# Sink-and-window attention issued in rounds of two steps, with one projection job between the value products and the transposes

### Which function is being tuned?

```python
Q = (X @ Wq).reshape(b, t, 16, 64); K = (X @ Wk).reshape(b, t, 4, 64); V = (X @ Wv).reshape(b, t, 4, 64)
logits = einsum('bthd,bshd->bhts', Q / sqrt(64), repeat(K, 4))
P = softmax(where(causal & (sink_band | window_band), logits, -inf))
x = x + einsum('bhts,bshd->bthd', P, repeat(V, 4)).reshape(b, t, 1024) @ Wo      # X is layernorm(x)
x = x + ffn(layernorm(x))                                                        # ternary w1, gelu, layernorm, ternary w2
```

### Which lines change?

The 18 steps are issued as 9 rounds of two. In a round TensorE runs the scores of both steps, the value products of the round before the last, the round's first job (the early job), the transposes of the last round's probabilities, and then the other jobs (the late jobs). VectorE runs the late copies of the last round, both masks and maxima, the early job's copy, one pair of reciprocals for both steps, and then the lower part of the outputs. ScalarE runs all exponentials of the round, then the upper part of the outputs, then one copy of both steps' transposes. The probabilities get three buffers of two steps each, the transposes' two PSUM banks become one tensor of two slots, and the scores of the two steps lie in two halves of the same two banks. The table of jobs is laid out by rounds. The transposes of the ternary weights (T), of which two stood in the last step, all come after the last batch.

```diff
-        JOBS_AT = {0: [("Q", 4, 0), ("V", 2, 0), ("T", 2, 4), ("T", 3, 4)],
-                   1: [("O", 4, -1), ("T", 4, 4), ("T", 5, 4)],
-                   2: [("Q", 5, 0), ("T", 6, 4), ("T", 7, 4)],
...
-                   8: [("O", 7, -1), ("X", 0, 1)],
-                   9: [("X", 1, 1), ("O", 0, 0)],
-                   10: [("Q", 0, 1)],
...
-                   17: [("O", 3, 0), ("V", 1, 1), ("T", 0, 3), ("T", 1, 3)]}
+        JOBS_AT = {0: [("Q", 4, 0), ("O", 4, -1), ("V", 2, 0), ("T", 0, 4), ("T", 1, 4), ("T", 2, 4)],
+                   1: [("Q", 5, 0), ("K", 1, 0), ("V", 3, 0), ("T", 3, 4), ("T", 4, 4), ("T", 5, 4)],
+                   2: [("Q", 6, 0), ("O", 5, -1), ("T", 6, 4), ("T", 7, 4)],
+                   3: [("Q", 7, 0), ("O", 6, -1), ("X", 0, 1), ("B", 0, 4)],
+                   4: [("X", 1, 1), ("O", 7, -1), ("O", 0, 0), ("B", 1, 4)],
+                   5: [("Q", 0, 1), ("O", 1, 0), ("B", 2, 4)],
+                   6: [("Q", 1, 1), ("K", 0, 1)],
+                   7: [("S", 0, 3), ("Q", 2, 1), ("O", 2, 0), ("V", 0, 1), ("S", 1, 3)],
+                   8: [("Q", 3, 1), ("O", 3, 0), ("V", 1, 1)]}
...
 ScalarE, body:
+                    for of, batch, job in late_jobs_before(phase, b, d):
                         if job in HI_ORDER:
                             hi_part(of, batch, job)
-                    if s % 2 and has(phase, 0 if s >= 5 else -1):
-                        y_hi_part(b, s - 5)
                     if has(phase, 0):
-                        exps(b, s)
-                    if has(phase, 0 if s >= 2 else -1):
-                        pt_part(b, s - 2)
+                        exps(b, 2 * d)
+                        exps(b, 2 * d + 1)
+                    for job in early_jobs(phase, d):
+                        if job in HI_ORDER:
+                            hi_part(phase, b, job)
+                    if has(phase, 0 if d >= 2 else -1):
+                        y_hi_part(b, d - 2)
+                    if has(phase, 0 if d >= 1 else -1):
+                        pt_part(b, d - 1)
...
 VectorE:
+            def reciprocals(b, d):
+                dve.wait_ge(exp_done, at(b, STEPS, 2 + 2 * d + 2))
+                dve.wait_ge(norm_done, at(b, STEPS, 2 + 2 * d))
+                dve.tensor_scalar(row_rec[:, :, :], row_sum[:, :, :, 0], TINY, None, ALU.max).then_inc(rec_chain, 1)
+                dve.wait_ge(rec_chain, at(b, ROUNDS, d + 1))
+                dve.reciprocal(row_rec[:, :, :], row_rec[:, :, :]).then_inc(rec_ready, 1)
...
-                    if has(phase, 0 if s >= 1 else -1):
-                        reciprocals(b, s - 1)
+                    for of, batch, job in late_jobs_before(phase, b, d):
+                        lo_part(of, batch, job)
                     if has(phase, 0):
-                        mask_and_max(b, s)
-                    for of, batch, job in jobs_before(phase, b, s):
-                        lo_part(of, batch, job)
-                    if s % 2 and has(phase, 0 if s >= 5 else -1):
-                        y_lo_part(b, s - 5)
+                        mask_and_max(b, 2 * d)
+                        mask_and_max(b, 2 * d + 1)
+                    for job in early_jobs(phase, d):
+                        lo_part(phase, b, job)
+                    if has(phase, 0):
+                        reciprocals(b, d)
+                    if has(phase, 0 if d >= 2 else -1):
+                        y_lo_part(b, d - 2)
...
 GpSimd, body:
-                    if has(phase, 0 if s >= 1 else -1):
-                        normalise_probs(b, s - 1)
...
+                    if has(phase, 0):
+                        normalise_probs(b, 2 * d)
+                        normalise_probs(b, 2 * d + 1)
...
 TensorE, body:
-                for s in range(STEPS):
+                for d in range(ROUNDS):
                     if has(phase, 0):
-                        scores_of(phase, b, s)
-                    if has(phase, 0 if s >= 2 else -1):
-                        transpose_probs(b, s - 2)
...
-                    for job in jobs_of(phase, s):
+                        scores_of(phase, b, 2 * d)
+                        scores_of(phase, b, 2 * d + 1)
+                    if has(phase, 0 if d >= 2 else -1):
+                        outputs_of(phase, b, d - 2)
...
+                    for job in early_jobs(phase, d):
                         job_product(phase, b, job)
-                    if s % 2 == 0 and has(phase, 0 if s >= 4 else -1):
-                        outputs_of(phase, b, s - 4)
+                    if has(phase, 0 if d >= 1 else -1):
+                        transpose_probs(b, d - 1)
+                    for job in jobs_of(phase, d)[1:]:
+                        job_product(phase, b, job)
```

More of the change, by code:

```diff
@@ L24 @@
 PAIR = 9
+ROUNDS = STEPS // 2
 JOB_BANKS = 3
@@ L173, in layer_kernel @@
             ps_job = [psum.enter_context(nc.psum_tensor(f"ps_job{i}", [P, 512], F32)) for i in range(JOB_BANKS)]
-            ps_pt = [psum.enter_context(nc.psum_tensor(f"ps_pt{i}", [P, 512], F32)) for i in range(2)]
+            ps_pt = psum.enter_context(nc.psum_tensor("ps_pt", [P, 2, 512], F32))
             ps_y = psum.enter_context(nc.psum_tensor("ps_y", [P, 512], F32))
@@ L295, in layer_kernel @@
         MOVES = [len(pieces(t)) + len(SINKS_WITH[t]) for t in range(NQ)]
-        MOVE_AT = {2: (1, 0, ("Q", 5, 0)), 3: (2, 0, ("K", 1, 0)), 5: (3, 0, ("V", 3, 0)), 17: (0, 1, ("V", 1, 1))}
+        MOVE_AT = {0: (1, 0, ("Q", 4, 0)), 1: (2, 0, ("Q", 5, 0)), 2: (3, 0, ("V", 3, 0)), 8: (0, 1, ("V", 1, 1))}
         LAST_WRITER = (1, 4, 6, 8)
-        ORDER = [j for s in range(STEPS) for j in JOBS_AT.get(s, [])]
+        ORDER = [j for d in range(ROUNDS) for j in JOBS_AT[d]]
         HI_ORDER = [j for j in ORDER if j[0] == "X"]
@@ L317, in at, with jobs_of @@
             return b[0] * per_batch + (b[1] * per_batch + offset)
-        def jobs_of(phase, s):
-            return [j for j in JOBS_AT.get(s, []) if has(phase, j[2])]
+        def jobs_of(phase, d):
+            return [j for j in JOBS_AT[d] if has(phase, j[2])]
         def job_offset(phase, job):
@@ L325, in job_offset, with early_jobs, late_jobs_before @@
                         NEXT_JOBS - PREV_JOBS if phase in (MID, LAST) else LAST_JOBS - PREV_JOBS)
-        def jobs_before(phase, b, s):
-            if s:
-                return [(phase, b, j) for j in jobs_of(phase, s - 1)]
+        def early_jobs(phase, d):
+            return jobs_of(phase, d)[:1]
+        def late_jobs_before(phase, b, d):
+            if d:
+                return [(phase, b, j) for j in jobs_of(phase, d - 1)[1:]]
             before = {PRE: None, FIRST: PRE, MID: MID, LAST: MID, DRAIN: LAST}[phase]
-            return [(before, (b[0], b[1] - 1), j) for j in jobs_of(before, STEPS - 1)] if before is not None else []
+            return [(before, (b[0], b[1] - 1), j) for j in jobs_of(before, ROUNDS - 1)[1:]] if before is not None else []
         def hi_offset(phase, job):
@@ L429, in body @@
                           .then_inc(x_loaded, 16)
-                    if s in MOVE_AT and has(phase, MOVE_AT[s][1]):
-                        t, _, behind = MOVE_AT[s]
+                    if d in MOVE_AT and has(phase, MOVE_AT[d][1]):
+                        t, _, behind = MOVE_AT[d]
                         move_values(phase, b, t, behind)
-                    if phase == LAST and s == 8:
+                    if phase == LAST and d == 4:
                         sp.wait_ge(job_free, job_done(phase, b, "Q", 7))
@@ L506, in normalise_probs @@
                 un = Unit(u)
-                p = probs[0:un.rows, un.slot3, 0:2 * un.groups, 0:un.keys]
-                pool.wait_ge(rec_ready, at(b, STEPS, 2 + u + 1))
-                pool.tensor_tensor(p, p, row_rec[0:un.rows, un.slot2, 0:2 * un.groups].unsqueeze(2)
+                p = probs[0:un.rows, u // 2 % 3, un.slot, 0:2 * un.groups, 0:un.keys]
+                pool.wait_ge(rec_ready, at(b, ROUNDS, 1 + u // 2 + 1))
+                pool.tensor_tensor(p, p, row_rec[0:un.rows, un.slot, 0:2 * un.groups].unsqueeze(2)
                                    .to_broadcast([un.rows, 2 * un.groups, un.keys]), ALU.mult).then_inc(norm_done, 1)
             def body(phase, b):
-                for s in range(STEPS):
-                    if has(phase, 0 if s >= 1 else -1):
-                        normalise_probs(b, s - 1)
-                    if s in KEY_STEPS and has(phase, KEY_STEPS[s][2]):
-                        lay_out_keys(phase, b, *KEY_STEPS[s])
-                    if has(phase, 1) and s == POW_STEP:
+                for d in range(ROUNDS):
+                    if d in KEY_ROUNDS and has(phase, KEY_ROUNDS[d][2]):
+                        lay_out_keys(phase, b, *KEY_ROUNDS[d])
+                    if has(phase, 0):
+                        normalise_probs(b, 2 * d)
+                        normalise_probs(b, 2 * d + 1)
+                    if has(phase, 1) and d == 1:
                         power(b)
```

(99 more changed lines are left out.)

90 lines of the change are left out of this document (42 added, 48 removed).

### What does the profiler show before the change?

The page is one execution under the profiler, slowest core; times in us unless marked ns, Lnnn a source line. Parts: engine busy times, 40 slices in busy tenths (PEclk is TensorE's granted clock), DMA queues, the critical chain, the costliest instruction groups (busy, mean ns, idle before and its releaser), DMA issues.

```text
span 704.2 us, 17610 instructions
## 1 busy us (share of the span) xinstructions
PE 648.4 (92%) x4860; PEld 526.3 (75%) x4860; DVE 504.0 (72%) x2447; ACT 487.6 (69%) x1593; POOL 298.5 (42%) x340
## 2 busy tenths in 40 slices
PE   1887999999999999999999999998697999999996
PEld 0665787687777777768867876876575899999996
DVE  5583777668667766866866776568775888888884
ACT  3174767667676776766767676665534999999994
POOL 1142334234243332423423343334312878778774
PEclk9998999999999999999999999999799999999999
DMA  7024101001000100100000010015000000000000
GB/s 188 32 62 136 32 9 46 2 6 31 15 0 20 30 0 4 39 7 3 25 22 0 8 42 0 4 33 173 1 1 30 16 30 23 29 30 22 31 31 30
DMA packets 23603, 21.88 MB, mean 31 GB/s; under 512 B 4929, under 2 KB 22801, under 8 KB 23569
## 3 DMA queue, kind: packets, MB, share of 16 engines
q1 hardware_dynamic: 21664, 18.85, 8.8%
q10 hardware_dynamic: 1904, 2.62, 1.4%
HBM read 10.23 MB, written 4.19 MB: 20 GB/s over the span
## 4 chain that ended last, share of the span: by engine, by line
PE 37%; issue 36%; POOL 12%; DVE 7%; ACT 3%; SPq 2%; DMA 1%; POOLq 1%; DVEq 0%; ACTq 0%
POOL probs L509 9%; PE ps_o L1085 4%; PE ps_o L1086 4%; PE ps_z L1085 4%; PE ps_z L1086 4%; PE ps_th L1098 4%; PE ps_job L959 3%; PE ps_job L961 3%; PE ps_job L960 3%; PE ps_score L974 2%; PE ps_y L1004 2%; PE ps_pt L985 2%; POOL kb L503 2%; SPq L419 1%; DVE probs L762 1%
## 5 line engine op out<-in xcount | busy, mean ns | idle before, releaser
L584 ACT ACTIVATE probs<-probs,neg_max 120x128 f32<-120x128 f32 (+3 forms) x544 | 207.8, 383 | 134.0 <-DVE neg_max L762 133.3
L509 POOL TENSOR_TENSOR probs<-probs,row_rec 120x512 f32<-120x512 f32 (+1 forms) x144 | 134.3, 933 | 302.1 <-DVE row_rec L776 302.1
L762 DVE CUSTOM_DVE_ANT_0 probs<-ps_score,mask_block 120x128 f32<-120x128 f32 (+1 forms) x416 | 96.3, 284 | 42.0 <-issue 42.0
L974 PEld LDWEIGHTS ps_score<-kb,q 64*120 64x120 f32 (+2 forms) x1088 | 70.1, 181 | 51.2 <-issue 30.2
L974 PE MATMUL ps_score<-kb,q 64*120 64x128 f32 (+3 forms) x1088 | 96.9, 294 | 10.7 <-DVE neg_max L762 10.5
L584 ACT ACTIVATION_READ_ACCUMULATOR probs<-probs,neg_max 120x1 f32 (+2 forms) x544 | 101.6, 187 | 0.0
L532 POOL TENSOR_TENSOR hg<-hid,gain 128x1024 f32<-128x1024 f32 x32 | 77.0, 2408 | 36.3 <-ACT hid L631 36.3
L985 PE MATMUL ps_pt<-ident,probs 120*128 120x120 f32 (+3 forms) x544 | 88.2, 283 | 0.4 <-POOL probs L509 0.2
L959 PE MATMUL ps_job<-wo_hi,y_hi 128*128 128x256 f32 x256 | 79.2, 309 | 0.7
L594 ACT ACTIVATE pt<-ps_pt 128x480 f32<-128x480 f32 (+1 forms) x144 | 75.9, 527 | 0.5 <-PE ps_pt L985 0.5
L1004 PE MATMUL ps_y<-pt,v_all 128*64 128x240 f32 (+3 forms) x576 | 72.0, 371 | 4.5 <-DMA v_all<-v_all 3.0
(11 more groups left out here) (135 smaller groups left out, 1482.4 us busy)
## 6 DMA issues: line engine op xcount, KB each, us to landing
x_all<-in_L_attn_X_dram SPq DMA_DIRECT2D x8, 512.0 KB, 3.4
out_dram<-f_out SPq DMA_DIRECT2D x32, 128.0 KB, 1.7
w_raw<-in_L_ffn_w_dram SPq DMA_DIRECT2D x2, 1024.0 KB, 6.7
v_all<-v_st SPq DMA_DIRECT2D x16, 112.0 KB
st_wq<-in_L_attn_Wq_dram ACTq DMA_DIRECT2D x1, 1024.0 KB, 8.4
st_wo<-in_L_attn_Wo_dram ACTq DMA_DIRECT2D x4, 256.0 KB, 10.4
v_all<-v_st SPq DMA_DIRECT2D x16, 64.0 KB
v_all<-v_all SPq DMA_DIRECT2D x56, 4.0 KB
```

What stands on the lines that cost most here:

```text
L509: pool.tensor_tensor(p, p, row_rec[0:un.rows, un.slot2, 0:2 * un.groups].unsqueeze(2) .to_broadcast([un.rows, 2 * un.groups, un.keys]), AL ...
L584: last = act.activation(p, p, ACT.Exp, scale=-1.0, bias=neg_max[0:un.rows, un.slot2, 2 * r + g:2 * r + g + 1], accum_out=row_sum[0:un.rows ...
L762: last = dve.tensor_tensor_reduce(probs[0:un.rows, un.slot3, group, 0:un.keys], ps_score[g][0:un.rows, r * un.keys:(r + 1) * un.keys], mas ...
L974: last = pe.matmul(ps_score[g][0:un.rows, r * un.keys:(r + 1) * un.keys], query_rows(un, g, r), kb[HD * g:HD * g + HD, un.block, 0:un.keys ...
```

### What were the times without the change?

| what | value |
|---|---|
| median of 3 runs | 704.14 us (703.24 to 704.49) |
| profiled execution, its own time | 705.97 us |
| profiled execution, its span | 704.2 us |
| TensorE busy | 648.4 us (92%) |
| VectorE busy | 504.0 us (72%) |
| ScalarE busy | 487.6 us (69%) |
| GpSimd busy | 298.5 us (42%) |
| granted TensorE clock, mean | 0.985 |

### Did it help?

New time over old: 0.9758, so faster.

The kernel takes 686.53 us (median of four runs, 685.99 to 687.86) against 703.69 us before (703.1 to 704.49): 0.9758 of the time, 95% interval 0.974 to 0.9777, 17.2 us less. The forecast was 694 us.

What follows compares the result with a forecast made beforehand. TensorE was taken to bound the middle batches' attention; 1.36 (wait) + 1.1 (joints) - 1.0 (longer VectorE and ScalarE loop) = 1.5 us a batch, 10 us over seven batches, giving 694 us, range 682 to 707.

Steps and rivals of the forecast that it cites:

- TensorE's list of work: Attention of the middle batches: TensorE sets the time, 59.9 us a batch, 6.65 us for two steps.
- The wait at the first query product: Middle batches, TensorE waiting for the lower part of the transposed tokens: would go, giving back 1.36 us a batch.
- The joints: TensorE, middle batches: two 0.12 us gaps in two steps become one between scores and products, saving 1.1 us a batch.
- The longer loop of VectorE and ScalarE: Rounds 0, 1, 2 and 4: loop about 7 us against TensorE's 6.5, losing 1 us a batch.
- The last batch and the drain: End of the kernel, few jobs and all ternary-weight transposes late: taken as even, give or take 4 us.
- The strongest way to the other side: Every round's products held 0.5 us by reciprocals and lower outputs, 4.5 us a batch, about 718 us; chance of slower 0.22.

### Why was the prediction right in direction and short in size?

The main cause of the 17.2 us is that the scores of two steps are issued together: sixteen score matmuls in a row take 1.07 us from start to start where two groups of eight took 2 x 0.63 us, 1.7 us in a batch of nine rounds. With the products beside this one group, scores and products also start anew between other work only 9 times a batch instead of 18, which is worth another 1.4 us. Together TensorE's order saved 3.0 us a batch. The pairing of the scores put into the old kernel, with its old wait left in, gave 687.6 us; the whole change gave 686.5.

- **What bounds the kernel.** The prediction took TensorE's list of work as the bound of the middle batches. Right: a wait of 1.35 us a batch, removed in the old kernel by swapping two jobs, brought 1.6 us a batch and 10 us in all (693.5 us).
- **The wait at the first query product**, for VectorE's lower part of the transposed tokens, was forecast to go, for 1.36 us a batch. It went: 6.8 us from 100 to 410 us before, none after.
- **The joints** were priced at 1.1 us a batch, from a gap of 0.12 us between the weight loads of scores and transposes. This term was mis-sized. Without waits a batch fell from 58.3 to 55.3 us, 3.0 us. The prediction looked at the joint between scores and transposes and held that the matmuls themselves stay; but a group of eight score matmuls carries about 0.2 us that the second eight of a row don't pay again (1.07 - 0.63 = 0.44), and runs of scores and products, which were halved, cost about 0.16 us each. Splitting the transposes back into two groups cost only 0.3 us a batch and left the time at 687.0 us, so one group of transposes is not the gain.
- **The longer loop of VectorE and ScalarE** was forecast to lose 1.0 us a batch in rounds 0, 1, 2 and 4. It lost 1.87, in two places: 1.5 us at the value products of round 4, where VectorE's normalisation of the next batch's four token tiles at the end of round 2 had made the masks of round 3 late, and 0.35 a round earlier. The token transpose of round 4, which the prediction also named, had no such wait. The prediction also missed that the four tiles, now in a row, run beside GpSimd's work and take 2.62 us. With two of them moved to where GpSimd idles a batch took 56.23 us, 0.89 of it waits at the products, and the kernel 676.4 us.
- **The sum.** Forecast: 1.36 + 1.1 - 1.0 = 1.5 us a batch, 10 us. Measured at the full clock: 1.47 - 1.87 from the waits and 3.0 from the order, 2.6 us a batch. The low price of the joints made the sum short; the small price of the loss partly covered it.
- **The last batch and the drain** were taken as even, give or take 4 us; they were 1.4 us shorter. The first batch was 7.1 us shorter, part of it clock: 0.95 granted there before, 1.00 after. Two falls in the middle batches after, about 1.65 us each (58.85 against 57.20 us a batch), took 3.3 us back.
- **The strongest way to the other side** was that reciprocals and lower outputs, behind all eight exponentials, hold the products 0.5 us in every round, for 718 us. The products waited in two rounds of nine only, and the longer wait was due to late masks.
- **The job between products and transposes**, which gives the change half its name, is not what pays: with the job behind the transposes a batch at the full clock took 57.18 us against 57.16.

### What carries over to other kernels?

Where one engine is busy throughout, compare the starts of its groups in both orders: a small group may carry a fixed price that disappears when two of its kind are issued in one go, and that price is not seen as idle time. Try such a pairing by itself before reordering everything around it. When an elementwise engine's work is gathered into one block, look what its neighbour runs at that time.

### What had not been expected of the hardware

The same normalisation of one token tile on VectorE (128 x 256, from SBUF to SBUF) takes very different times. The line's instructions in the kernel before, then after (duration ns min/median/max):

```profile
L806 DVE TENSOR_SCALAR xn<-x_all,moments,rstd x32: 397/404/485, 10.0 to 415.8; 128x256 f32 x24, 128x256 f32<-128x256 f32 x8
```

```profile
L814 DVE TENSOR_SCALAR xn<-x_all,moments,rstd x32: 400/591/1125, 10.2 to 396.3; 128x256 f32 x24, 128x256 f32<-128x256 f32 x8
```

After, three of the four tiles of a middle batch run while GpSimd normalises probabilities and then lays out keys, and take 0.59, 1.12 and 0.73 us; the fourth, with GpSimd idle, takes 0.40. In the kernel before the tiles lay one to a step, at most beside the last 0.2 us of a GpSimd instruction, and took 0.40 to 0.41 us in the middle batches. With two tiles moved behind the masks, those two took 0.40 us each. The Trainium skill (Trainium Architecture — The Big Picture, What this means for kernel authors) says that VectorE and GpSimd share a pair of SBUF ports, which one of them holds exclusively rather than both getting part of the bandwidth. The trace agrees: each slow tile ends 0.15 us after a GpSimd instruction has ended (the second tile at 222.45, the normalisation at 220.22 + 2.08 = 222.30), as one that was held would, and not one that ran at a slower pace throughout.

Why a group of eight score matmuls carries about 0.2 us of its own was not tested. Its place shows in the starts of the 128-column groups: the profile's rows come in pairs, and a pair takes 0.11 us, but the first and the last pair of a group take 0.21 each, of eight as of sixteen rows. So sixteen in a row pay it once. Products that stand between jobs and transposes instead of beside scores cost 1.1 to 1.5 us a batch.
